# Tokens stage with the weight split inside it, late low parts, and bias product and gate turn over 128 rows

## The chip, the cores and the metric

The kernel runs on one core of one Trainium2 chip. The time is device microseconds of one execution, from the first to the last instruction with what the launch adds around them. An execution under the profiler gives the trace: the span from the first to the last instruction, and every instruction of each engine in it.

## The reference, cut to what matters

The input is 4 x 2048 tokens of 256 features, in float32. The result is x plus an attention over the normalised tokens plus a gated expert layer over the same normalised tokens.

```python
xn = layernorm(x)
q, k, v = xn @ Wq.T + bq, xn @ Wk.T + bk, xn @ Wv.T + bv          # 16 heads of 16
q_hel, k_hel = per-head product with Whel (64 x 16) + bhel, pairs normalised, reordered
attn = softmax(0.5 * q.k / 4 + 0.5 * (qn.kn) / 32)                 # 2048 x 2048 per head
x + (attn @ v) @ Wo.T + bo + shared(xn) + routed(xn)

shared = silu(X @ sW1 + sb1) @ sW2 + sb2
activation = sqrt(softplus(X @ routing_W.T + expert_bias))         # 8 experts
combine = the two largest of the 8, the others zero
routed = sum over e of combine[e] * (silu(X @ rW1[e] + rb1[e]) @ rW2[e] + rb2[e])
```

## The kernel before

There are four stages, one behind the other, each in a block of its own with all engines meeting at its end: `split_weights`, `tokens`, `attention` and `project`. They hand data on through scratch tensors in HBM.

**Products in three parts.** A float32 product is made of three float32r ones. Each operand is split into a rounded high part and a low part (the value less its high part), and high x high, high x low and low x high are summed in PSUM. `exact` (L366 to L371) does this over the two 128-row chunks of the features, six matmuls for one result; `second_layer` does it for each of the nine experts (one shared, eight routed), 27 matmuls for 128 tokens, and then adds a bias product.

**split_weights (L49 to L109)** loads all weights. VectorE makes the high and low parts of `wcat` (all first-layer weights, 256 x 1928), of `w2`, of the biases `b2` (30 rows: ten biases three times, of which one third holds low parts) and of the helical weights (98 x 4096). SyncE's queue stores the split helical weights to the scratch `WS`, once for each of the four batches (L83), and waits for those stores before the block ends.

**tokens (L112 to L599)** goes over 16 tiles of 512 tokens: a first batch of four written out, a hardware loop of two trips over a batch, and a last batch written out. In a tile t every engine has its order written by hand:

- TensorE: `project_qk(0)` and `(1)`; the four `128x264` groups for values and routing logits (VR; the third waits until VectorE has taken the first out of PSUM, L418); `project_qk(2)` and `(3)`; `second_layer` of the tile before for its four sub-tiles s, each with the bias product (L395) last, and `turn_gate(t)` (L373 to L378) between s = 2 and s = 3; then nine first-layer products of this tile, with the transposes of the next tile's tokens after the fifth.
- ScalarE: a table load (L318), `round_qk` (L289), the router's Exp and Ln, eight copies of even and odd columns (`pairs_of`, L294), a table load (L330), `copy_gate_t` (L300), then SiLU (L306) and rounding (L313) of the nine hidden tiles in turns, the last five roundings at the end of the tile.
- VectorE: `low_qk` (L479), `take_vr` (L487, L489), the router (absolute value L544, then L547 to L556, `means` of the next tile, then the ranking L565 to L573 once GpSimd's power, L265, is in), `normalise` (L467), `take_y`, `split_gate` (L500, L502), and for the hidden tiles `weigh_hid` (L509) and `low_hid` (L513), of which the last three (L591, L592) close the tile.
- SyncE's queue: a load of x, the stores of q, k and v, the gates out to `GS` and back broadcast to 128 partitions (`gate_b`, L220), sixteen stores of pairs, and the store of the tile before's result.

The queue `hid` has six slots, so SiLU of a hidden tile waits for the `low_hid` six before it. `v` and `gate_s` have two buffers.

**attention (L602 to L927)** takes the 64 heads, in a hardware loop of 30 trips of two heads with a trip's worth written out before and behind it. **project (L1157 to L1201)** divides by the softmax sums and applies Wo.

What the turn and the bias product look like before:

```python
mm = pe.matmul(ps_v[0:GB, 0, s * P:(s + 1) * P], gate[:, s].rearrange("p r e -> p (r e)"), a["ident_sb"][:, :], start=True, stop=True)
mm = pe.matmul(out, gate_s[:, j % 2, s * P:(s + 1) * P], a["b2_split"][:, :], start=False, stop=True)
```

## Time and profile before

| what | us |
|---|---|
| median of 3 runs (lowest, highest) | 4055.14 (4055.12, 4062.62) |
| the profiled execution's own time | 4063.48 |
| its span, first to last instruction | 4061.7 |
| TensorE busy (share of the span) | 3814.0 (94%) |
| VectorE busy | 2550.2 (63%) |
| ScalarE busy | 2645.9 (65%) |
| mean granted clock of TensorE, as a share of its full speed | 0.976 |

The stages lie in this order on the trace: the weight split from 0 to 44 us, the tokens from 44 to 742 us, the attention to about 3899 us, the projection to the end. In the rows below PE is TensorE's matmul, PEld its weight load, ACT ScalarE, DVE VectorE, POOL GpSimd, SPq the DMA queue of SyncE. A timeline row gives the start in us, the duration in us, engine, line, operation, what it writes and reads, how many instructions are merged into it, and in brackets the idle time of the engine just before it with what ended it.

### The profile page before, as it was taken

What the parts mean: (1) busy time and instruction counts of PE and PEld (TensorE: products, weight loads), DVE (VectorE), ACT (ScalarE), POOL (GpSimd) and SP (SyncE); (2) the same over time, 40 slices, a digit from 0 to 9 for tenths busy, and PEclk for the clock granted to TensorE, in tenths of its full rate; (3) what the DMA queues carried; (4) which work ended last, traced back from release to release, by engine and by line L of the source; (5) the groups of instructions that cost most, each with busy time, mean ns of one, the idle gap of its engine ahead of it and who ended that gap; (6) DMA issues with size and microseconds to landing.
All of it is one profiled execution on the core that took longest, in us unless ns stands there. A gap on an engine that the chain in (4) does not pass through costs nothing. (4 is left out here: it accounts for less than half of the span.)

```text
span 4061.7 us, 62930 instructions
## 1 busy us (share of the span) xinstructions
PE 3814.0 (94%) x21986; PEld 2727.2 (67%) x21986; DVE 2550.2 (63%) x3443; ACT 2645.9 (65%) x2914; POOL 107.9 (3%) x59
## 2 busy tenths in 40 slices
PE   3998999499999999999999999999999999999955
PEld 2887888366666666666666666666666666666634
DVE  4666666566666666666666666666666666666512
ACT  2555555177777777777777777777777777777720
POOL 0111111000000000000000000000000000000000
PEclk9999999699999999999999999999999999999978
DMA  5565565444454444454454445455445444545336
GB/s 192 192 196 183 181 200 176 114 106 108 111 112 103 103 111 110 108 111 106 108 114 107 103 104 115 106 110 111 105 110 114 103 103 109 112 107 111 85 112 236
DMA packets 263183, 508.35 MB, mean 125 GB/s; under 512 B 68658, under 2 KB 157520, under 8 KB 252624
## 3 DMA queue, kind: packets, MB, share of 16 engines
q1 hardware_dynamic: 254642, 498.79, 49.7%
q10 hardware_dynamic: 8448, 8.39, 0.6%
q8 instruction: 50, 0.82, 0.1%
q14 instruction: 43, 0.35, 0.0%
HBM read 188.40 MB, written 116.26 MB: 75 GB/s over the span
## 5 line engine op out<-in xcount | busy, mean ns | idle before, releaser
L784 ACT ACTIVATE sb_probs<-ps_attention 128x1024 f32<-128x1024 f32 x2048 | 1970.2, 1028 | 799.6 <-PE ps_attention L832 729.9
L832 PE MATMUL ps_attention<-sb_qa,sb_ka 128*128 128x512 f32 x4096 | 1303.1, 399 | 4.5 <-DMA sb_qb<-sb_shift_lo 4.5
L832 PE MATMUL ps_attention<-sb_qb,sb_kb 114*128 114x512 f32 x4096 | 1289.9, 396 | 0.0
L832 PEld LDWEIGHTS ps_attention<-sb_qa,sb_ka 128*128 128x128 f32 x4096 | 767.4, 190 | 280.5 <-issue 111.4
L844 PE MATMUL ps_attention<-sb_probs,sb_v_ones 128*32 128x512 f32 x8192 | 916.2, 594 | 0.0
L832 PEld LDWEIGHTS ps_attention<-sb_qb,sb_kb 114*128 114x128 f32 x4096 | 776.4, 190 | 180.8
L844 PEld LDWEIGHTS ps_attention<-sb_probs,sb_v_ones 128*32 128x32 f32 x8192 | 355.2, 110 | 450.5 <-issue 271.7
L1035 DVE COPY sb_o_sb<-ps_attention 128x512 f32<-128x512 f32 x64 | 44.2, 691 | 443.2 <-PE ps_attention L844 443.2
L943 DVE COPY sb_q_own<-ps_attention 128x512 f32<-128x512 f32 x128 | 87.9, 687 | 249.7 <-PE ps_attention L859 249.7
L370 PE MATMUL ps_tokens<-sb_xt_hi,sb_w_hi 128*128 128x512 f32 x416 | 171.4, 412 | 12.5 <-ACT sb_hid L306 7.3
L306 ACT ACTIVATE sb_hid<-ps_tokens,sb_b_sb 128x512 f32<-128x512 f32 x144 | 99.1, 688 | 122.2 <-PE ps_tokens L370 119.8
L388 PE MATMUL ps_tokens<-sb_w_hi,sb_hid_hi 128*128 128x256 f32 x576 | 167.3, 290 | 0.0
L370 PE MATMUL ps_tokens<-sb_xt_hi,sb_w_lo 128*128 128x512 f32 x416 | 167.2, 402 | 0.0
L370 PE MATMUL ps_tokens<-sb_xt_lo,sb_w_hi 128*128 128x512 f32 x416 | 167.0, 401 | 0.0
L995 DVE TENSOR_REDUCE sb_row_max<-ps_attention 128x8 f32<-128x1024 f32 x128 | 150.8, 1219 | 22.4 <-PE ps_attention L877 22.4
L392 PE MATMUL ps_tokens<-sb_w_hi,sb_hid_lo 128*128 128x256 f32 x576 | 162.5, 282 | 0.8 <-DVE sb_hid_lo L513 0.8
L389 PE MATMUL ps_tokens<-sb_w_lo,sb_hid_hi 128*128 128x256 f32 x576 | 161.9, 281 | 0.0
L1174 PE MATMUL ps_project<-sb_wo,sb_normed 128*128 128x256 f32 x256 | 81.9, 490 | 78.1 <-DVE sb_normed L1190 78.1
L859 PE MATMUL ps_attention<-sb_q_src,sb_hel_w 98*128 98x512 f32 x256 | 104.6, 409 | 41.0 <-DMA sb_q_src<-QE 15.8
L943 DVE COPY sb_q_mate<-ps_attention 128x512 f32<-128x512 f32 x128 | 88.5, 691 | 85.8 <-PE ps_attention L859 85.8
L877 PEld LDWEIGHTS ps_attention<-sb_kb,sb_qb 48*128 48x128 f32 x1024 | 120.5, 190 | 23.5 <-issue 23.5
L1007 DVE TENSOR_SCALAR sb_shift_hi<-ps_attention 16x128 fp32r<-16x128 f32 x64 | 17.9, 279 | 185.3 <-PE ps_attention L885 185.3
(130 smaller groups left out, 4270.4 us busy)
## 6 DMA issues: line engine op xcount, KB each, us to landing
sb_ka<-sb_k_high SPq DMA_DIRECT2D x256, 256.0 KB, 4.4
sb_gate_b<-GS SPq DMA_DIRECT2D x32, 1024.0 KB, 6.9
sb_qa<-sb_q_high SPq DMA_DIRECT2D x128, 256.0 KB, 3.5
sb_qa<-sb_q_low SPq DMA_DIRECT2D x128, 256.0 KB, 4.7
sb_qb<-sb_q_high SPq DMA_DIRECT2D x128, 256.0 KB, 5.4
sb_kb<-sb_k_low SPq DMA_DIRECT2D x128, 256.0 KB, 5.5
sb_q_src<-QE SPq DMA_DIRECT2D x128, 128.0 KB, 5.4
sb_k_src<-KE SPq DMA_DIRECT2D x128, 128.0 KB, 2.5
```

The costliest lines, as they stand in the source:

```text
L306: act.activation(hid[:, (j * NX + e) % RING, :], ps_a[:, e % 2, :], ACT.Silu, bias=a["b1_sb"][:, e:e + 1]).then_inc(silu_done, 1)
L370: mm = pe.matmul(out, lhs[l](c), rhs[r](c), start=(k == 0), stop=(k == len(terms) - 1))
L388: pe.matmul(out, hid_hi[:, e, s * P:(s + 1) * P], w2_hi[:, e, :], start=(e == 0), stop=False)
L389: pe.matmul(out, hid_hi[:, e, s * P:(s + 1) * P], w2_lo[:, e, :], start=False, stop=False)
L392: pe.matmul(out, hid_lo[:, e, s * P:(s + 1) * P], w2_hi[:, e, :], start=False, stop=False)
L784: act.activation(probs[:, tb % GROUP, half * HALF:(half + 1) * HALF], ps_s[:, BUF[k], :], ACT.Exp, scale=0.125).then_inc(exp_done, 1)
L832: mm = pe.matmul(ps_s[:, BUF[k], c * 512:(c + 1) * 512], rows[K][s][0:depth, tb * P:(tb + 1) * P], rows[Q][s][0:depth, at:at + 512], start ...
L844: mm = pe.matmul(ps_o[32 * c:32 * c + 32, :], v_ones[:, s, tb, :], probs[:, tb % GROUP, c * 512:(c + 1) * 512], start=(tb == 0), stop=(tb ...
L859: pe.matmul(ps_h, hel_w[:, mine, :], src[w][:, chunk * 512:(chunk + 1) * 512], start=True, stop=True).then_inc(hel_ready, 1)
L877: mm = pe.matmul(ps_s[:, SPARE[part], r * P:(r + 1) * P], q[:, blk * P:(blk + 1) * P], sample, start=True, stop=True)
L943: dve.tensor_copy(dst[:, chunk * 512:(chunk + 1) * 512], ps_h).then_inc(hel_out, 1)
L995: dve.tensor_reduce(row_max[:, 0, part * half:(part + 1) * half], ps_s[:, SPARE[part], :].rearrange("p (r t) -> p r t", r=half), AX.X, ALU ...
```

## The change

- `split_weights` and its block are gone. The tokens stage loads x first, then the identity and `wcat` in two parts (`W_PARTS`: columns 0 to 776, and the nine first-layer matrices). ScalarE makes the high parts (`round_w`), VectorE the low parts (`low_w`). `w2` and `b2` are split by VectorE in tile 0 (`split_w2`, behind `means`). The raw weights lie in buffers that the stage uses later (`pairs`, `gate_b`, `y`), so that their first users wait for the split.
- The helical weights are split in four chunks, one in each tile of the first batch (`split_hel`), loaded at the tile's start and stored to `WS` at its end by SyncE's queue (`load_hel`, `store_hel`).
- The last three `low_hid` of a tile (`LATE_LOWS`) move from its end to behind the absolute value of the router in the next tile.
- The bias product comes first in each sub-tile (`bias`), and takes 128 rows: `gate_s` and `b2_split` are 128 partitions, with zeros below the 30. `turn_gate` turns 128 columns (`gate` is 128 wide, filled with ones) instead of 30, and stands behind the bias product of s = 3 and ahead of that sub-tile's 27 matmuls.
- `v` and `gate_s` have one buffer each; the projection's two semaphores for its loads become one.

```diff
-def split_weights(nc, a):
...
+        HEL_CHUNK = H * 2 * P // TILES
+        W_PARTS = ((0, W1_COL), (W1_COL, WCOLS))
...
+        gate = sb("gate", [P, SUB, P])
+        gate_parts = gate[:, :, 0:GB].rearrange("p s (r e) -> p s r e", r=3)
...
+        gate_s = sb("gate_s", [P, TOK], F32R)
...
+        w_raw = pairs[:, :, :, :, :].rearrange("p r m o t -> p (r m o t)")[:, 0:EC * WCOLS].rearrange("p (c n) -> p c n", c=EC)
+        w2_raw = gate_b[:, :, :].rearrange("p e t -> p (e t)")[:, 0:NX * E].rearrange("p (e n) -> p e n", e=NX)
+        b2_raw = y[0:GB, 0, :]
+        b2_rounded = y[0:GB, 1, :].bitcast(F32R)
+        hel = sb("hel", [GROWS, HEL_CHUNK], F32R)
+        hel_rounded = xn[0:GROWS, :, :].rearrange("p s e -> p (s e)").bitcast(F32R)
...
+                def load_hel(j):
+                    wait(sp, hel_out, j * B * 16)
+                    sp.dma_start(hel[:, :].bitcast(F32), a["hel_w"][:, j * HEL_CHUNK:(j + 1) * HEL_CHUNK]).then_inc(hel_in, 16)
+
+                def store_hel(j):
+                    sp.wait_ge(hel_split_ready, j + 1)
+                    heads = H // TILES
+                    for b in range(B):
+                        sp.dma_start(a["WS"][b * H + j * heads:b * H + (j + 1) * heads].rearrange("h k n -> k h n"),
+                                     hel[:, :].bitcast(F32).rearrange("k (h n) -> k h n", h=heads)).then_inc(hel_out, 16)
+
+                load_x(0, 0)
+                sp.dma_start(a["ident_sb"][:, :], a["ident"]).then_inc(ident_in, 16)
+                for part, (lo, hi) in enumerate(W_PARTS):
+                    sp.dma_start(w_raw[:, :, lo:hi], a["wcat"].rearrange("(c p) n -> p c n", p=P)[:, :, lo:hi]).then_inc(w_in[part], 16)
+                    if part == 0:
+                        sp.dma_start(a["bqk_sb"][:, :], a["bqk"]).then_inc(bias_in, 16)
+                        sp.dma_start(a["bvr_sb"][:, :], a["bvr"].partition_broadcast(P)).then_inc(bias_in, 16)
+                load_x(1, 1)
+                sp.dma_start(a["b1_sb"][:, :], a["b1"]).then_inc(late_in, 16)
+                sp.dma_start(w2_raw, a["w2"]).then_inc(late_in, 16)
+                sp.dma_start(b2_raw, a["b2"]).then_inc(late_in, 16)
+                sp.dma_start(a["low_gate"][:, :], a["low_b2"]).then_inc(late_in, 16)
+                sp.dma_start(a["earlier_sb"][:, :], a["earlier"].partition_broadcast(P)).then_inc(late_in, 16)
+                sp.dma_start(low_row[:, :], a["low_row"]).then_inc(hel_in, 16)
...
+                        if first:
+                            load_hel(j)
...
+                        if first and j == 0:
+                            sp.wait_ge(w_lo_ready, 3)
...
+                        if first:
+                            store_hel(j)
...
+                def round_w(part):
+                    lo, hi = W_PARTS[part]
+                    act.wait_ge(w_in[part], 16)
+                    for c in range(EC):
+                        last = act.activation(a["w_hi"][:, c, lo:hi], w_raw[:, c, lo:hi], ACT.Copy)
+                    last.then_inc(w_hi_ready, 1)
+
+                round_w(0)
                 round_xt(0, 0)
+                round_w(1)
+                act.wait_ge(bias_in, 32)
...
+                        mm = pe.matmul(ps_v[:, 0, s * P:(s + 1) * P], gate[:, s, :], a["ident_sb"][:, :], start=True, stop=True)
...
+                def bias(t, s):
+
+                    if s == 0:
+                        pe.wait_ge(gate_s_ready, t + 1)
                     if s % 2 == 0:
                         wait(pe, y_ready, 2 * t - 1 + s // 2)
+                    pe.matmul(ps_y[:, s // 2, (s % 2) * E:(s % 2 + 1) * E], gate_s[:, s * P:(s + 1) * P], a["b2_split"][:, :],
+                              start=True, stop=False)
+
+                def second_layer(t, s):
+
+                    out = ps_y[:, s // 2, (s % 2) * E:(s % 2 + 1) * E]
                     for e in range(NX):
                         if s == 0:
                             pe.wait_ge(hid_hi_ready, t * NX + e + 1)
-                        pe.matmul(out, hid_hi[:, e, s * P:(s + 1) * P], w2_hi[:, e, :], start=(e == 0), stop=False)
+                        pe.matmul(out, hid_hi[:, e, s * P:(s + 1) * P], w2_hi[:, e, :], start=False, stop=False)
                         pe.matmul(out, hid_hi[:, e, s * P:(s + 1) * P], w2_lo[:, e, :], start=False, stop=False)
                         if s == 0:
                             pe.wait_ge(hid_lo_ready, t * NX + e + 1)
-                        pe.matmul(out, hid_lo[:, e, s * P:(s + 1) * P], w2_hi[:, e, :], start=False, stop=False)
-                    if s == 0:
-                        pe.wait_ge(gate_s_ready, t + 1)
-                    mm = pe.matmul(out, gate_s[:, j % 2, s * P:(s + 1) * P], a["b2_split"][:, :], start=False, stop=True)
+                        mm = pe.matmul(out, hid_lo[:, e, s * P:(s + 1) * P], w2_hi[:, e, :], start=False, stop=(e == NX - 1))
                     if s % 2:
...
                         if not start:
                             for s in range(SUB):
-                                second_layer(t - 1, j - 1, s)
-                                if s == 2:
+                                bias(t - 1, s)
+                                if s == SUB - 1:
                                     turn_gate(t)
+                                second_layer(t - 1, s)
...
+                def low_w(part):
+                    lo, hi = W_PARTS[part]
+                    dve.wait_ge(w_hi_ready, part + 1)
+                    for c in range(EC):
+                        last = dve.tensor_tensor(a["w_lo"][:, c, lo:hi], w_raw[:, c, lo:hi], a["w_hi"][:, c, lo:hi].bitcast(F32), ALU.subtract)
+                    last.then_inc(w_lo_ready, 1)
+
+                def split_w2():
+                    dve.wait_ge(late_in, LATE_IN)
+                    dve.tensor_copy(a["w2_hi"][:, :, :], w2_raw)
+                    dve.tensor_copy(b2_rounded, b2_raw).then_inc(w2_hi_ready, 1)
+                    dve.wait_ge(w2_hi_ready, 1)
+                    dve.tensor_tensor(a["w2_lo"][:, :, :], w2_raw, a["w2_hi"][:, :, :].bitcast(F32), ALU.subtract)
+                    dve.scalar_tensor_tensor(out=a["b2_split"][0:GB, :], in0=b2_rounded.bitcast(F32), scalar=a["low_gate"][:, 1:2],
+                                             in1=b2_raw, op0=ALU.mult, op1=ALU.add).then_inc(w_lo_ready, 1)
+
+                def split_hel(j):
+                    dve.wait_ge(hel_in, (j + 2) * 16)
+                    dve.tensor_copy(hel_rounded, hel[:, :].bitcast(F32)).then_inc(hel_rounded_ready, 1)
+                    dve.wait_ge(hel_rounded_ready, j + 1)
+                    dve.scalar_tensor_tensor(out=hel[:, :], in0=hel_rounded.bitcast(F32), scalar=low_row[:, 0:1],
+                                             in1=hel[:, :].bitcast(F32), op0=ALU.mult, op1=ALU.add).then_inc(hel_split_ready, 1)
...
                 normalise(0, 0, 0)
+                low_w(0)
                 low_xt(0, 0)
+                low_w(1)
+                dve.wait_ge(bias_in, 32)
...
+                        if not (first and j == 0):
+                            for e in range(NX - LATE_LOWS, NX):
+                                low_hid(t - 1, j - 1, e)
...
+                        if first and j == 0:
+                            split_w2()
...
+                        if first:
+                            dve.wait_ge(xt_ready, t + 1)
+                            split_hel(j)
+                            dve.wait_ge(hel_split_ready, j + 1)
...
-                        for e in range(NX - 3, NX):
-                            low_hid(t, j, e)
...
-        split_weights(nc, a)
```

## Rows read from the trace of the kernel before

**Rows 1.** Busy time by stretch: busy us and instructions by engine, granted clock, DMA share, GB/s.

```profile
0.00:44.00 44.00, 0.00 (x0) 0.00 (x0) 17.57 (x10) 0.00 (x0) 0.20 (x4) 1.00 0.78 260
480.00:520.00 40.00, 37.67 (x223) 32.97 (x223) 24.72 (x62) 21.11 (x34) 6.68 (x3) 0.96 0.60 191
1400.00:2000.00 600.00, 600.00 (x3517) 409.78 (x3516) 401.89 (x462) 441.32 (x453) 0.00 (x0) 1.00 0.48 108
```

**Rows 2.** Timeline of the first 58 us, all engines.

```profile
19.12 15.27 SPq L83 DMA_DIRECT2D WS<-sb_hel_split  x4
...
23.89 1.35 DVE L104 CAST sb_w_hi<-sb_w_raw 128x2304 fp32r<-128x2304 f32 x1
...
27.94 0.47 DVE L108 SCALAR_TENSOR_TENSOR sb_b_split<-sb_b_rounded,sb_low_gate,sb_b_raw 30x256 fp32r<-30x256 f32 x1
...
44.06 1.51 SPq L190 DMA_DIRECT2D sb_x<-x  x3
...
48.27 1.40 DVE L456 BATCH_NORM_STATS2 sb_stats<-sb_x 128x6 f32<-128x256 f32 x4 [19.86 <-DMA sb_x<-x]
...
57.43 0.77 PE L370 MATMUL ps_tokens<-sb_xt_hi,sb_w_hi 128*128 128x512 f32 x1 [2.46 <-DVE sb_xt_lo L473]
```

**Rows 3.** Timeline of TensorE in tile 10: a bias product, and the turn of the gates.

```profile
495.91 0.28 PE L392 MATMUL ps_tokens<-sb_w_hi,sb_hid_lo 128*128 128x256 f32 x1
496.12 0.38 PE L395 MATMUL ps_tokens<-sb_b_split,sb_gate_s 30*128 30x256 f32 x1
496.43 0.39 PE L388 MATMUL ps_tokens<-sb_w_hi,sb_hid_hi 128*128 128x256 f32 x1
496.65 0.27 PE L389 MATMUL ps_tokens<-sb_w_lo,sb_hid_hi 128*128 128x256 f32 x1
496.76 0.28 PE L392 MATMUL ps_tokens<-sb_w_hi,sb_hid_lo 128*128 128x256 f32 x1
...
500.14 1.06 PE L377 MATMUL ps_tokens<-sb_ident,sb_gate 128*30 128x128 f32 x8
501.12 0.39 PE L388 MATMUL ps_tokens<-sb_w_hi,sb_hid_hi 128*128 128x256 f32 x1
```

**Rows 4.** Timeline of TensorE around eight turns of 128 columns, in tile 1.

```profile
131.82 1.04 PE L361 MATMUL ps_tokens<-sb_ident,sb_xn 128*128 128x128 f32 x8
132.62 0.48 PE L370 MATMUL ps_tokens<-sb_xt_hi,sb_w_hi 128*128 128x512 f32 x1
```

**Rows 5.** Timeline, three engines, around TensorE's wait in the VR products of tile 10.

```profile
477.48 2.70 ACT L313 ACTIVATE sb_hid_hi<-sb_hid 128x512 fp32r<-128x512 f32 x5
480.19 1.28 ACT L318 ACT_TABLE_LOAD   x1
...
479.34 2.49 DVE L513 TENSOR_TENSOR sb_hid_lo<-sb_hid,sb_hid_hi 128x512 fp32r<-128x512 f32 x4
482.21 0.75 DVE L479 SCALAR_TENSOR_TENSOR sb_qk_lo<-ps_tokens,sb_bqk_sb,sb_qk_hi 128x512 fp32r<-128x512 f32 x1 [0.38 <-ACT sb_qk_hi L289]
...
483.42 0.59 PE L370 MATMUL ps_tokens<-sb_w_hi,sb_xt_hi 128*128 128x264 f32 x1 [2.33 <-DVE sb_logit L489]
```

**Rows 6.** Who waited for whom on TensorE, 57 to 735 us: total, times, longest.

```profile
PE ps_tokens L370 <- DVE sb_logit L489: 39.5, 15, 4.7
```

**Rows 7.** Timeline of VectorE in tile 10, from the router to the gates.

```profile
487.56 0.18 DVE L547 TENSOR_SCALAR sb_one_ex<-sb_ex 128x32 f32<-128x32 f32 x1 [0.37 <-ACT sb_ex L322]
...
488.66 0.75 DVE L479 SCALAR_TENSOR_TENSOR sb_qk_lo<-ps_tokens,sb_bqk_sb,sb_qk_hi 128x512 fp32r<-128x512 f32 x1 [0.31 <-ACT sb_qk_hi L289]
...
495.72 0.43 DVE L565 TENSOR_TENSOR sb_above<-sb_active 128x256 f32<-128x256 f32 x1 [3.15 <-POOL sb_active L265]
...
497.88 0.40 DVE L573 SCALAR_TENSOR_TENSOR sb_gate<-sb_rank,sb_active 128x32 f32<-128x32 f32 x3
```

**Rows 8.** Timeline at the token loop's jump back, TensorE and ScalarE.

```profile
387.84 0.77 PE L370 MATMUL ps_tokens<-sb_xt_hi,sb_w_hi 128*128 128x512 f32 x1 [2.52 <-issue]
...
395.26 1.28 ACT L318 ACT_TABLE_LOAD   x1 [6.63 <-issue]
```

More of the change, by code:

```diff
@@ L332, in batch @@
                             copy_gate_t(t)
+                        if first and j == 0:
+                            act.wait_ge(late_in, LATE_IN)
                         silu(t, j, 0)
@@ L597, in _ @@
                 batch(B - 1, False, True)
+                for e in range(NX - LATE_LOWS, NX):
+                    low_hid(T - 1, TILES - 1, e)
                 take_y(T - 1, (TILES - 1) % 4, 0)
```

120 lines of the change are left out of this document (35 added, 85 removed).

## The prediction

> **What bounds the kernel now.** I read the stretches of busy time first, to see which engine sets the end of each stage. In the first 44 us TensorE runs nothing and VectorE 17.57 us: the weight split has the chip to itself. In the tokens TensorE is busy 37.67 of 40 us, in the attention 600 of 600, at a granted clock of 1.00 [rows 1]. So two kinds of time can be won: the opening stretch without TensorE, and TensorE's own time or waits in the tokens. The attention isn't touched.
>
> Second I read the timeline of the opening. VectorE is done with its split at 28.4 us; what holds the block until 44.06 is the queue's four stores of the helical weights, issued from 19.12 us on. Only then is x loaded; VectorE has it 4.21 us later, and the first real product starts at 57.43 us, 13.37 us behind the load [rows 2].
>
> Third, TensorE inside one tile. Two things are to be seen. Around each bias product of 30 rows the matmuls, else 0.11 to 0.12 us apart, stand 0.21, 0.31 and 0.22 us apart: 0.74 us from 495.91 to 496.65 where three steps of 0.12 would be 0.36 [rows 3]. And in the VR products TensorE waits 2.33 us for VectorE's logits [rows 5], 39.5 us in 15 waits over the stage [rows 6].
>
> **Part 1, the split inside the tokens.** Removed: the opening block. The first product then comes 13.37 us behind the start of the load of x, as now, if the weights don't come later than the tokens. I add 0.7 us of start-up, an estimate, since nothing but issuing lies ahead: 14.1 us, against 57.43, a gain of 43.3. Check of the cover: ahead of the first columns of wcat lie x (512 KB), the identity (64 KB) and they themselves 776 KB, 1.35 MB; at the opening's mean of 260 GB/s [rows 1] that is 5.2 us, landed by about 8 us. ScalarE rounds 2 x 776 columns at its 0.54 us for 512 (five in 2.70 us [rows 5]), 1.6 us, done near 9.6; VectorE's low parts at 0.62 us for 512 (four in 2.49), 1.9 us. Both fit before the transposed tokens are ready to be rounded, near 12 (most of the 13.37 us behind the load). The second part (1152 KB more, and some 130 KB of biases) lands near 11.5 us; its rounding takes 2.4 us and its low parts 2.8, between ScalarE's rounding of the tokens and its first high part of q, which needs six matmuls to be over first. I take nothing for it. If the loads ran at 200 GB/s instead, the second part would come about 3 us late: bounds 40 and 44.
>
> Moved to tile 0: the split of w2 and b2, 23.89 to 28.41, 4.5 us on VectorE [rows 2]. It lies where VectorE waits 3.15 us for GpSimd's power [rows 7], so the gates of tile 0 come 1.4 us later. In tile 0 the turn stands behind five first-layer products, with more room than the 1.86 us of a steady tile (below). Nothing. Moved to tiles 0 to 3: a quarter each of the helical split, by VectorE's 0.62 us for 512 two passes over 1024 columns, 2.5 us, ahead of `normalise`. The tokens so made are wanted by TensorE only behind all 108 matmuls of the second layer and five first-layer products. Nothing. Queue: four stores and one load a tile. The 6.3 MB took 24.9 us in the opening (19.12 to 44.06), a quarter is 6.2 us; the queue waits for them at the next tile's start, with the stores of q, k and v behind it, and the gates' store, wanted some 17 us behind the VR products (483.42 to 500.14 [rows 3, 5]). I take nothing for it, bound 6.2 us in each of three tiles, 19 us. If that cover is gone, the gates' broadcast and the weighing come late.
>
> **Part 2, bias product and turn over 128 rows.** A bias product of the shape of its neighbours should take one step of 0.12 us, saving 0.38 us each. That is my reading of the rows: the cost sits at the change of shape, before and after, not in the 30 rows themselves. The turn now takes 0.98 us from its start to the next product; eight turns of 128 columns take 0.80 us [rows 3, 4]. So 4 x 0.38 plus about 0.1 is 1.6 us per tile, in 15 tiles, and 1.5 us for the last four products behind the loop, where nothing but TensorE is left. Bounds: 0 (only the 30 rows' own shape matters little) and 1.7. The Trainium skill speaks against it: "TensorE: Matmul & The Clock Gate", section LDWEIGHTS, says that a 32 x 128 weight load costs the same as 128 x 128, so the rows matter nothing; by that the part would be worth 0 and the sum 43. The Trainium skill's "TensorEngine Tiling (Array Packing)", Key Properties, says that changing the tiling mode drains the array; by that the 0.38 us goes, and the trace agrees with that one (0.21 and 0.31 us beside a 30-row product).
>
> **Part 3, the late low parts.** They leave the end of the tile: three of 0.62 us, 1.9 us [rows 5]. But VectorE isn't what is late there: it has finished them at 481.83 and waits 0.38 us for ScalarE's high part of q, which stands behind five roundings (2.70 us) and a table load (1.28 us) [rows 5]. The third VR group is released by VectorE after that. ScalarE's row is not changed, so I expect TensorE's wait of 2.33 us to stay as it is: gain 0. What they cost at their new place: 1.87 us on VectorE behind the absolute value, in which 0.37 us of waiting for Exp and 0.31 us for the third high part are absorbed [rows 7]; the power, the ranking and the gates come 1.2 us later. Before, the gates were ready at 498.28 and turned at 500.14, 1.86 us of room [rows 3, 7]. The turn now comes earlier too: three bias products of 0.50 us make way for four of 0.12, 1.0 us. 1.2 + 1.0 - 1.86 is 0.34, with the waking 0.4 us: TensorE waits for the gates in each tile. The next matmuls of s = 3 are queued behind that wait. The products that read the late low parts (s = 0) need the first of the three 18 steps, 2.1 us, after their start, which VectorE makes. So 1.6 - 0.4 = 1.2 us per tile. Bounds: 1.6 (no wait) and 0.5 (a wait of the full 1.1 us, if more of the 1.87 shows).
>
> One buffer for v and for the split gates: their last readers (a store issued early in the tile before, and the fourth bias product, ahead of the turn) are long done. The projection's one semaphore waits for the same loads. Both nothing. The jump back of the token loop (2.52 and 6.63 us of issue [rows 8]) stays.
>
> **Sum.** 43.3 + 15 x 1.2 + 1.5 = 62.8 us. The profiled execution of before took 4063.48 us; by its rows the changed one would take 4000.7. The median of the runs is 8.3 us lower, 4055.14, and I forecast against that: 4055.1 - 62.8 = 3992.3, so 3992 us.
>
> **Rivals.**
> - *Rows matter nothing.* The 0.38 us belongs to the place, not to the shape, or comes back at another switch. For it: the fp32r and fp32 forms next to each other at the turn also differ in pace. Against: the other 27 products of a sub-tile, all of one shape, keep 0.12 us. It gives 43.3, so 4012. 6%.
> - *The VR wait goes.* If the end of VectorE's tile were what releases it, 15 x 2.33 = 35 us more, 3957. For it: the chain of waits names VectorE 15 times [rows 6]. Against: the 0.38 us for ScalarE just ahead [rows 5]. 6%.
> - *The queue holds the first batch.* The helical stores are as serial there as in the opening, 24.9 us back: 4017. For it: 15.27 us for the issue of four such stores [rows 2]. Against: they have a quarter of the size and most of a tile. 6%.
> - *Slower: code loading at the attention's jumps.* The program is laid out anew, and the attention's loop jumps back 29 times. The token loop's jump costs TensorE 2.52 us [rows 8]; the attention shows no such gap now, busy 600 of 600 us [rows 1]. If each jump cost TensorE as much, 29 x 2.52 = 73 us: 4065. It decides from 62.8 / 29 = 2.2 us a jump. 2%.
> - That the change doesn't do what it says holds for its late low parts, in my forecast already.
>
> **How the numbers follow.** My forecast has 80%, with a range of its own: the start 40 to 44, a tile 0.5 to 1.6, the end 1.1 to 1.5, so 49 to 70 us, 3985 to 4006; runs of one kernel differ by 7.5 us, so 3978 to 4010. The range for 8 in 10 reaches to the first rival at 4012, and leaves the two outer ends: 3977 to 4013. A measurement of this kernel tells 0.2% (8 us) from no change. Faster by more needs over 8 of the 62.8 us: all cases but the last, and some loss for what I haven't thought of: 0.96; within 0.2% 0.02; slower 0.02.
>
> **What would show it.** In the profile of the changed kernel: the first product of shape 128x512 at 13 to 17 us; the bias products 0.12 us from both neighbours; the turn 0.8 to 0.9 us long; a wait of TensorE for the gates of 0.2 to 0.6 us in 15 tiles; the wait for the logits still near 2.3 us; VectorE waiting about 2.3 us (0.38 + 1.9) for the first high part of q; each tile about 1.2 us shorter. I am wrong if the wait for the logits shrinks, if the bias products keep their gaps, or if the start of the first product lies beyond 20 us.

## The result and the profile after

The changed kernel took **4006.6 us** (median of 4 runs, 4005.36 to 4012.16) against 4056.19 us for the kernel before on the same chip (4 runs, 4055.12 to 4062.62): a ratio of **0.9877**, 95% interval 0.986 to 0.9894, 49.6 us faster. The forecast was 3992.0 with a range of 3977 to 4013: the right side and inside the range, with 14.6 us of the gain not there.

First the head of the page of the changed kernel's profile: span and instructions, busy time, and two of its rows in 40 slices.

```profile
span 4005.0 us, 62953 instructions
...
PE 3796.5 (95%) x21986; PEld 2727.0 (68%) x21986; DVE 2545.9 (64%) x3449; ACT 2651.5 (66%) x2918; POOL 110.1 (3%) x61
...
PE   7899998599999999999999999999999999999956
...
PEclk9999999799999999999999999999999999999978
```

TensorE is busy 95% of the span, and the opening stretch without it is short. Its timeline shows the first real product, and around a turn of the gates in the token loop the bias product and the turn:

```profile
14.14 0.77 PE L368 MATMUL ps_tokens<-sb_xt_hi,sb_w_hi 128*128 128x512 f32 x1 [2.42 <-DVE sb_xt_lo L483]
...
451.34 0.29 PE L397 MATMUL ps_tokens<-sb_w_hi,sb_hid_lo 128*128 128x256 f32 x1
451.46 0.28 PE L384 MATMUL ps_tokens<-sb_b_split,sb_gate_s 128*128 128x256 f32 x1
451.58 1.05 PE L375 MATMUL ps_tokens<-sb_ident,sb_gate 128*128 128x128 f32 x8
452.39 0.36 PE L393 MATMUL ps_tokens<-sb_w_hi,sb_hid_hi 128*128 128x256 f32 x1
452.59 0.28 PE L394 MATMUL ps_tokens<-sb_w_lo,sb_hid_hi 128*128 128x256 f32 x1
```

The first product comes at 14.14 us (57.43 in [rows 2], forecast 14.1). The bias product stands 0.12 us from both neighbours (0.21 and 0.31 in [rows 3]), and the turn 0.81 us from the next product (0.98). All three are as forecast. (In 12 of the 15 turns behind tile 0 the turn stands 0.12 us behind the bias product; in the others, 0.21 to 0.39.) Then who waited for whom on TensorE, in the tokens:

```profile
PE ps_tokens L368 <- DVE sb_logit L499: 43.1, 15, 5.5
...
PE ps_tokens L368 <- ACT sb_hid L299: 8.4, 3, 4.2
PE ps_tokens L368 <- DVE sb_xt_lo L483: 2.4, 1, 2.4
PE ps_tokens L368 <- issue: 2.1, 1, 2.1
```

From tile 5 on the wait for the logits is 2.33 us, as before (2.02 at the jump back); in tiles 1 to 4 it has grown (up to 5.5 us), so that the total is 43.1 us for 39.5 [rows 6]. TensorE's 2.1 us of issue at the jump (2.52 in [rows 8]) stayed. The wait for the gates that the forecast had in 15 tiles isn't there.

To see where 50 us came from I took both kernels again on one chip (the two repeats below; spans 4055.1 and 4005.1 us) and cut each token stage at VectorE's absolute value of the logits, which runs once a tile. The rows of the two kernels (times of one: shortest, median, longest in ns; first and last of 16):

```profile
L544 DVE SCALAR_TENSOR_TENSOR sb_absl<-sb_logit x16: 191/193/197, 66.3 to 686.4; 128x32 f32<-128x32 f32 x16
```

```profile
L577 DVE SCALAR_TENSOR_TENSOR sb_absl<-sb_logit x16: 191/193/195, 23.0 to 641.2; 128x32 f32<-128x32 f32 x16
```

The starts of these 16 instructions give the lengths of the tiles, and from them the account. Tile 0 has no second layer to run (that of a tile runs in the next one), so the 15 tiles of the forecast are tiles 1 to 14 and the last one, which lies behind the last start: its 1.2 us stand there beside the 1.5 for the end.

| stretch | before, us | changed, us | difference | forecast |
|---|---|---|---|---|
| up to the first one | 66.25 | 22.97 | -43.3 | -43.3 |
| tile 0 | 38.84 | 40.08 | +1.2 | 0 |
| tiles 1 to 4 | 165.39 | 173.48 | +8.1 | -4.8 |
| the tile with the jump back (7) | 47.94 | 42.17 | -5.8 | -1.2 |
| the nine others up to 14 | 368.02 | 362.49 | -5.5 | -10.8 |
| behind the last one | 3368.7 | 3363.9 | -4.7 | -2.7 |
| sum | 4055.1 | 4005.1 | -50.0 | -62.8 |

So three sizes are off: the first batch loses time, each later tile gains half of what it should, and the jump back gains without being forecast to. (The 1.2 us of tile 0 were 0.3 in the changed kernel's first profile.) The experiments take them one by one.

Tiles 1 to 4 of the changed kernel, in the profile first taken: the queue of SyncE in tile 1, and VectorE where it multiplies by the gates.

```profile
55.67 4.47 SPq L156 DMA_DIRECT2D WS<-sb_hel  x4
60.18 1.80 SPq L142 DMA_DIRECT2D sb_x<-x  x1
66.88 0.34 SPq L150 DMA_DIRECT2D sb_hel<-hel_w  x1
67.26 0.61 SPq L187 DMA_DIRECT2D QS<-sb_qk_hi  x1
...
80.09 1.36 SPq L196 DMA_DIRECT2D GS<-sb_gate_t  x1
85.51 0.82 SPq L199 DMA_DIRECT2D sb_gate_b<-GS  x2
...
90.44 1.90 DVE L519 TENSOR_TENSOR sb_hid<-sb_hid,sb_gate_b 128x512 f32<-128x512 f32 x3 [6.65 <-DMA sb_gate_b<-GS]
```

The queue is idle from 61.98 to 66.88 us, until the helical stores of the tile before have landed; then it works through the stores of q, k and v. ScalarE had the turned gates ready at 77.67 us, the queue stores them at 80.09, and from there to the first product with the gates it takes 10.4 us. VectorE stands 6.65 us. The same queue in tile 1 of the kernel before, first profile:

```profile
112.40 1.35 SPq L210 DMA_DIRECT2D KS<-sb_qk_lo  x1
121.79 0.30 SPq L217 DMA_DIRECT2D GS<-sb_gate_t  x1
```

There the stores of q, k and v start at 101.14 us, 4.8 us ahead of the absolute value, and end at 113.75, 8.0 us before the gates' store. In the changed kernel they start 4.4 us behind the absolute value, so these 8.0 us of room are used up and the gates' store is 2.4 us late.

In the later tiles (here tile 11) TensorE does this behind its wait for the logits:

```profile
475.82 0.39 PE L368 MATMUL ps_tokens<-sb_w_hi,sb_xt_hi 128*128 128x264 f32 x1 [2.33 <-DVE sb_logit L499]
...
477.11 0.39 PE L368 MATMUL ps_tokens<-sb_w_hi,sb_xt_lo 128*128 128x264 f32 x1
...
479.03 0.63 PE L368 MATMUL ps_tokens<-sb_xt_lo,sb_w_hi 128*128 128x512 f32 x1
479.46 0.63 PE L368 MATMUL ps_tokens<-sb_xt_hi,sb_w_hi 128*128 128x512 f32 x1
...
480.66 0.39 PE L368 MATMUL ps_tokens<-sb_xt_hi,sb_w_hi 128*128 128x512 f32 x1
480.89 0.39 PE L368 MATMUL ps_tokens<-sb_xt_hi,sb_w_lo 128*128 128x512 f32 x1
```

Products of 128x512 follow each other at 0.43 us instead of 0.23: a stretch of some 3 us at the lower clock (1.2 GHz), 1.5 us behind the 2.33 us of waiting. In the kernel before such a stretch comes in about one tile of three (a tile of 41.55 us where its neighbours take 40.6), now in every tile but that of the jump.

### The profile page after: what moved, and what is told of

Same layout as the page of the kernel before. It is cut to its first block and busy times, and to the rows that moved or that the text cites. A ratio compares the mean times of both kernels' runs of the same rounds, so it can differ in the third digit from the quotient of the medians.

```text
span 4005.0 us, 62953 instructions
## 1 busy us (share of the span) xinstructions
PE 3796.5 (95%) x21986; PEld 2727.0 (68%) x21986; DVE 2545.9 (64%) x3449; ACT 2651.5 (66%) x2918; POOL 110.1 (3%) x61
## 5 line engine op out<-in xcount | busy, mean ns | idle before, releaser
L901 PE MATMUL ps_attention<-sb_q_src,sb_hel_w 98*128 98x512 f32 x256 | 104.6, 408 | 41.3 <-DMA sb_q_src<-QE 16.0
```

Source lines behind the costliest of these rows:

```text
L901: pe.matmul(ps_h, hel_w[:, mine, :], src[w][:, chunk * 512:(chunk + 1) * 512], start=True, stop=True).then_inc(hel_ready, 1)
```

## The experiments

All ratios are to the kernel before on the same chip, with the 95% interval. "Tiles 10 to 13" is four tiles behind the jump back (two of the loop, two of the last batch), taken by the row of busy time by stretch.

**The two repeats.** The kernel before and the changed kernel once more, unedited, for the account above.

> The kernel before as it is, profiled once more. Its first profile lay 7 us above its median and showed a tile 7.7 us too long at the token loop's jump back. Theory (that stall differs from run to run, and was in the profiled execution and not in the median, so the sum made against the profile holds against the median only less those 7 us): a profile at 4055 to 4058 us has a tile of 41 to 44 us there. Rival (the stall is a constant of the kernel's layout, and the 7 us are elsewhere): the tile at the jump again 48 us whatever the time.

4056.36 us, ratio 0.9994 (0.9985 to 1.0004). The jump's tile took 47.94 us, 48.28 in the first profile: it isn't what makes one run of before longer than another.

> The changed kernel as it is, once more, beside the other three on one chip: 4003 to 4012. It is the base that the two edits below are held against, and shows whether e1 (4009.3), which was to be faster, and e3 (4013.0) really differ from it or lie within what one kernel does from chip to chip.

4007.04 us, ratio 0.9872 (0.9855 to 0.9888).

**The helical load later in the queue** (tiles 1 to 4).

```diff
-                        if first:
+                        if first and j == 0:
                             load_hel(j)
...
+                        if first and j > 0:
+                            load_hel(j)
                         sp.wait_ge(gate_t_out, t + 1)
```

> The changed kernel with the load of the next helical chunk moved behind the stores of k in SyncE's queue (tiles 1 to 3), so that the wait for the helical stores no longer stands ahead of the stores of q. Theory (the queue holds the first batch: in tile 1 the queue waits until 66.9 us, the gates' store goes out 2.4 us late and the broadcast lands 6.65 us late): tiles 1 to 3 shorten by 5 to 8 us together, total 3999 to 4002. Rival (not the order of the queue but the 1.6 MB of each tile's helical stores, which lie ahead in the DMA rings whatever the order): tiles 1 to 3 keep 44.6, 42.9 and 41.4 us within 0.5 us each, total 4005 to 4007. Either way tile 4 keeps its 44.2 us, as there no load waits.

4009.28 us, ratio 0.9885 (0.9868 to 0.9901): neither the expected 3999 to 4002 nor the rival's tiles. Tiles 1 to 4 took 174.3 us (173.5 in the changed kernel): the queue no longer waits ahead of q, k and v, and nothing is won. In its place VectorE waited 30.1 us in three waits for the chunk that now comes later, and TensorE 16.3 us in four waits for the normalised tokens, 9.9 us of it the start's. The stores of q, k and v began 0.6 us ahead of the absolute value of tile 1, but took 15.1 us (12.7 in the repeat of the changed kernel), and the gates' store went out at 16.0 us behind it, for 17.0. So the run took one delay out and put another in: moving the load is no cure, but whether the queue's wait costs is left open by it.

**Store and split in idle time.** The chunk's stores go behind the stores of k, VectorE's split of the chunk into its wait for the power.

```diff
+                        if first:
+                            store_hel(j)
                         sp.wait_ge(gate_t_out, t + 1)
...
-                        if first:
-                            store_hel(j)
                         if not (first and j == 0):
                             store_y(t - 1)
...
                             split_w2()
+                        if first:
+                            dve.wait_ge(xt_ready, t + 1)
+                            split_hel(j)
+                            dve.wait_ge(hel_split_ready, j + 1)
...
-                        if first:
-                            dve.wait_ge(xt_ready, t + 1)
-                            split_hel(j)
-                            dve.wait_ge(hel_split_ready, j + 1)
```

> The changed kernel with the helical parts split in VectorE's wait for the power and stored behind the stores of k, where the DMA engines were near idle, instead of at the tile's end; the load of the next chunk stays at the tile's start. Theory (the 1.6 MB of stores delays what is queued behind it: the gates and their broadcast, so tiles 1 to 4 take 173 us instead of about 161): tiles 1 to 4 take 160 to 166 us, total 7 to 13 us below the changed kernel. Rival (what lengthens these tiles is the added traffic itself, wherever it lies, or VectorE's added work): less than 4 us.

4000.45 us, ratio 0.9857 (0.984 to 0.9873). Tiles 1 to 4: 167.0 us, 6.5 less than in the changed kernel's repeat, two of them still 43.88 and 41.98. A part of the loss, not all, and just short of what was expected (166 at most).

**The copies later.** WS holds the helical weights four times. Here one copy is stored in the first batch, and the other three are made from it in the first tile of the last batch.

```diff
-                    for b in range(B):
+                    for b in range(1):
                         sp.dma_start(a["WS"][b * H + j * heads...
...
+                        if last and j == 0:
+                            sp.wait_ge(hel_out, TILES * 16)
+                            for c in range(1, B):
+                                sp.dma_start(a["WS"][c * H:(c + 1) * H], a["WS"][0:H]).then_inc(hel_out, 16)
```

> In the first batch each chunk of the helical weights is stored once instead of four times (1.57 MB instead of 6.3); the three other copies are made from the first one in memory, in the last batch, where the queue has little to do. If the bytes of the stores lengthen tiles 1 to 4 (173.5 us in the second run of the changed kernel), these come to 163 to 167 us, the run to 3997 to 4001 if the copies in the last batch hide, and to about 4004 if they cost half of it there. Rival: the helical split on VectorE and the order of the queue's work are what costs, not the bytes. Then tiles 1 to 4 stay at 171 us or more and the run at 4005 to 4009.

4003.71 us, ratio 0.9859 (0.9843 to 0.9876). Busy time by stretch, tiles 1 to 4 and tile 12 of this kernel:

```profile
61.71:222.82 161.11, 151.60 (x920) 135.34 (x919) 109.25 (x258) 91.30 (x144) 26.71 (x12) 0.97 0.67 215
506.43:553.69 47.26, 40.67 (x233) 35.94 (x232) 25.87 (x63) 22.92 (x36) 6.67 (x3) 0.90 0.69 228
```

and the same two stretches of the changed kernel, second profile:

```profile
63.05:236.53 173.48, 153.96 (x920) 137.57 (x920) 108.22 (x258) 91.72 (x144) 26.70 (x12) 0.93 0.70 223
521.17:561.18 40.01, 37.68 (x229) 33.89 (x228) 26.15 (x64) 22.77 (x36) 6.68 (x3) 0.96 0.64 202
```

Tiles 1 to 4 came down by 12.4 us to 161.1, the length of any four later tiles and less than the 163 to 167 expected, with the split on VectorE and the order of the queue unchanged. So **the three extra copies (1.18 MB and three issues a tile) are the whole loss of tiles 1 to 4**. Bytes and issues went together, so the run doesn't part them. TensorE's idle time (length less busy time) fell by 10.0 of the 12.4 us, its busy time, at a granted clock of 0.97 for 0.93, by the other 2.4. The idle time is mostly its wait for the logits in these tiles, first the changed kernel's repeat, then the one with one copy:

```profile
PE ps_tokens L368 <- DVE sb_logit L499: 17.9, 4, 5.3
```

```profile
PE ps_tokens L372 <- DVE sb_logit L503: 9.3, 4, 2.3
```

The queue's wait for the store ahead of the next load is as long as it was (12.8 us in three waits, 10.7 in the repeat), but it ends sooner. The stores of q, k and v begin 1.0 us behind the absolute value of tile 1 for 4.3, take about 13 us in both kernels, and the gates' store goes out at 14.4 us for 17.0. Summed over the four tiles that store goes out 9.8 us sooner, and the time from it to VectorE's first product with the gates is 6.8 us shorter (10.1 us in tile 1 and 10.4 in tile 4; with one copy 9.8 and 6.2). Both are parts of the loss: the late start of the stores of q, k and v, and a slower way for the gates behind it.

The copies aren't free where they went either: tile 12 grew by 7.3 us, since the queue's stores of v and k stand behind the copies:

```profile
506.42 6.14 SPq L195 DMA_DIRECT2D VS<-sb_v  x1
512.61 11.56 SPq L191 DMA_DIRECT2D KS<-sb_qk_hi  x1
...
526.96 1.46 SPq L200 DMA_DIRECT2D GS<-sb_gate_t  x1
...
537.77 1.90 DVE L523 TENSOR_TENSOR sb_hid<-sb_hid,sb_gate_b 128x512 f32<-128x512 f32 x3 [10.00 <-DMA sb_gate_b<-GS]
```

The same chain as in tile 1, the gates' store late and VectorE waiting 10 us, made at will by putting the bytes in front of it.

**Bias products and turn back to 30.**

```diff
-                        mm = pe.matmul(ps_v[:, 0, s * P:(s + 1) * P], gate[:, s, :], ...
+                        mm = pe.matmul(ps_v[0:GB, 0, s * P:(s + 1) * P], gate[:, s, 0:GB], ...
...
-                    pe.matmul(ps_y[...], gate_s[:, s * P:(s + 1) * P], a["b2_split"][:, :],
+                    pe.matmul(ps_y[...], gate_s[0:GB, s * P:(s + 1) * P], a["b2_split"][0:GB, :],
```

> The changed kernel with the bias product of 30 rows and the turn of 30 columns again, both at their new places. Theory (the change of shape costs TensorE 0.38 us at each bias product): gaps of 0.2 and 0.3 us come back on both sides of each of the 64 bias products, total 18 to 26 us slower than the changed kernel, 4025 to 4032. Rival (the row count matters nothing, the place did it): within 3 us of the changed kernel's 4006.6.

4018.53 us, ratio 0.9903 (0.9886 to 0.9919): 11.9 us slower than the changed kernel (4006.6), not 18 to 26. From the second layer's first product in a tile to the next product of the first layer it is 15.86 us instead of 14.32, near the 1.6 us of the forecast; but the low stretches are back to one tile of three.

**Bias products alone.** The kernel before with its bias products over 128 rows and nothing else of the change.

```diff
-        gate_s = sb("gate_s", [GB, 2, TOK], F32R)
+        gate_s = sb("gate_s", [P, 2, TOK], F32R)
...
+                pool.memset(gate_s[:, :, :].bitcast(F32), 0.0)
...
-                                ("b2_split", [B2_ROWS, E], F32R), ...
+                                ("b2_split", [P, E], F32R), ...
```

> The kernel before with its bias products alone over 128 rows (the turn stays at 30 columns, the rest of the change is left out). By the cost at the change of shape 4 x 0.38 = 1.5 us a tile go: 24 us, so 4032, if the low clock stays in one tile of three. If, as the changed kernel showed, a shorter second layer brings the low clock into each tile, about half of it is given back: 4040 to 4046. Rival: the rows matter nothing, and the bias products keep their gaps of 0.2 to 0.3 us: 4056.

4048.39 us, ratio 0.9976 (0.9966 to 0.9986): 9.8 us faster than before (4058.16 there), a little less than the 12 to 18 expected, and of 24 us that four products' gaps in 16 tiles make. The stretch of the second layer named above is 14.47 us in its tiles and 15.71 in those of before, 1.24 us less and not 4 x 0.38: the third bias product of before stood right beside the turn of 30 columns, and that side is still paid, and the last one's 0.10 us falls on the first-layer product behind the stretch (0.34 us to its successor instead of 0.23). The low stretch is in each of its tiles behind tile 0, and its jump's tile took 48.02 us.

**The turn alone.** The changed kernel with only the turn back to 30 columns (the first line of the diff above).

> The changed kernel with only the turn of the gates back to 30 columns; the bias products stay at 128 rows. The turn took 0.98 us with 30 columns before and four products' share of about 0.1 us was costed to its width: from 4007 to 4008 or 4009, which this can hardly tell from nothing; the trace tells it by the time from the turn's start to the next product. Rival: the turn's width carries a switch of its own on both sides, as the bias product did, 0.4 us or more a tile: 4013 or more.

4011.06 us, ratio 0.9878 (0.9861 to 0.9894), 4.0 us above the changed kernel's repeat and between the expected 4009 and the rival's 4013; the two intervals overlap, so the times don't settle it. The timeline does:

```profile
497.03 0.28 PE L384 MATMUL ps_tokens<-sb_b_split,sb_gate_s 128*128 128x256 f32 x1
497.24 1.06 PE L375 MATMUL ps_tokens<-sb_ident,sb_gate 128*30 128x128 f32 x8
498.22 0.38 PE L393 MATMUL ps_tokens<-sb_w_hi,sb_hid_hi 128*128 128x256 f32 x1
498.44 0.28 PE L394 MATMUL ps_tokens<-sb_w_lo,sb_hid_hi 128*128 128x256 f32 x1
```

From the product before the turn to the second one behind it it is 1.41 us here and 1.13 (451.46 to 452.59) in the changed kernel. The turn's width is worth 0.28 us a tile, not the 0.1 of the forecast: 0.09 us ahead of the turn, 0.17 from its start to the next product, 0.02 behind. (Tiles 10 to 13 took 163.75 us, 0.67 a tile more than in the changed kernel's repeat. TensorE's idle time is the same, 9.6 us in both; its granted clock is 0.96 for 0.97, which over a tile of 41 us makes some 0.4 us, by my estimate the rest.)

**The low parts back at the end of the tile.**

```diff
-                        if not (first and j == 0):
-                            for e in range(NX - LATE_LOWS, NX):
-                                low_hid(t - 1, j - 1, e)
...
+                        for e in range(NX - LATE_LOWS, NX):
+                            low_hid(t, j, e)
```

> The changed kernel with the last three low parts at the end of the tile again. Theory (ScalarE, not VectorE, sets TensorE's wait in the VR products, so the late low parts gain nothing and only push the gates 1.2 us back): the wait stays at 2.33 us in the tiles of the loop, the gates are ready 11.2 us behind the absolute value instead of 12.3, the total is 0 to 6 us below the changed kernel, 4001 to 4007. Rival (the late low parts shorten the wait): it grows by up to 1.9 us per tile, total 4010 to 4035.

4013.01 us, ratio 0.9891 (0.9874 to 0.9907), where 4001 to 4007 was expected. The wait for the logits is 2.33 us with and without them, and the nine tiles of the table took 362.35 us (362.49). What the median is higher by lies in the tile of the jump (43.61, 42.17) and can't be told from nothing by the intervals.

**The table load later.** ScalarE's load goes behind its first two high parts.

```diff
-                        act.preload_act_table_set(LN_SET)
                         round_qk(t, 0)
                         round_qk(t, 1)
+                        act.preload_act_table_set(LN_SET)
```

> The changed kernel with ScalarE's table load for Exp and Ln moved from ahead of the first high part of q to behind the second. Theory (the wait in the VR products ends with ScalarE's chain of roundings, table load and first high part): the wait falls from 2.33 to about 1.05 us in each tile, 15 x 1.28 = 19 us off, and the low clock behind it may go as well; total 3982 to 3990. Rival (VectorE's own order sets it): the wait stays above 2 us, total within 3 us of 4006.6.

3983.8 us, ratio 0.9821 (0.9805 to 0.9838), the largest effect of one edit. The timeline of ScalarE and TensorE in tile 11:

```profile
457.28 2.70 ACT L306 ACTIVATE sb_hid_hi<-sb_hid 128x512 fp32r<-128x512 f32 x5
459.89 1.25 ACT L282 ACTIVATE sb_qk_hi<-ps_tokens,sb_bqk_sb 128x512 fp32r<-128x512 f32 x2
461.15 1.28 ACT L313 ACT_TABLE_LOAD   x1
...
461.80 0.39 PE L368 MATMUL ps_tokens<-sb_w_hi,sb_xt_hi 128*128 128x264 f32 x1 [0.91 <-DVE sb_logit L499]
```

The wait fell from 2.33 to 0.91 us, by a little more than the load's 1.28: ScalarE's chain sets it, as the forecast read from the 0.38 us that VectorE waits for it [rows 5]. And the low stretch is gone from tiles 5, 6 and 8 to 14. That makes the clock measurable. Busy time by stretch over tiles 10 to 13, first the table load later, then the changed kernel, then the bias products alone; and for before the same four tiles:

```profile
426.48:578.11 151.63, 147.72 (x922) 131.59 (x921) 104.59 (x253) 90.78 (x144) 26.70 (x12) 1.00 0.62 207
```

```profile
438.52:599.81 161.29, 151.74 (x921) 135.50 (x920) 104.83 (x252) 91.16 (x144) 26.71 (x12) 0.97 0.62 194
```

```profile
477.63:639.29 161.66, 152.13 (x920) 135.03 (x919) 105.43 (x252) 91.09 (x144) 26.71 (x12) 0.96 0.62 194
```

```profile
487.00:650.52 163.52, 153.98 (x922) 133.58 (x921) 105.35 (x252) 90.96 (x144) 26.70 (x12) 0.99 0.61 190
```

The columns are the length, then busy time of TensorE, its loads, VectorE, ScalarE and GpSimd, then the granted clock. TensorE's idle time is 9.5 us in the last three, four waits of 2.33 and little else: no wait for the gates, no gain from the low parts. Its busy time at full clock is 147.7; the changed kernel spends 4.0 us more on the same products, 1.0 us a tile, at a clock of 0.97. Before has one tile of the four with it (41.55 against 40.6, 1.0 us, 0.24 a tile). So, net of a small wait for the gates that this kernel has (below), the shapes took (153.98 - 0.97 - 147.72) / 4 = 1.3 us a tile out, and the clock gave back 1.0 - 0.24 = 0.76: 0.56 us is left, the (163.52 - 161.29) / 4 that was measured.

**All together.** The store and split in idle time, the table load later, and ScalarE's last three roundings behind its second high part (the low parts that read them are late already, so they allow it).

```diff
...
-                        act.preload_act_table_set(LN_SET)
                         round_qk(t, 0)
                         round_qk(t, 1)
+                        if not (first and j == 0):
+                            for e in range(NX - LATE_LOWS, NX):
+                                round_hid(t - 1, j - 1, e)
+                        act.preload_act_table_set(LN_SET)
...
```

> e6 with ScalarE's table load behind the second high part of q (e4's edit) and with ScalarE's last three roundings of a tile moved behind it too, so that only two roundings stand ahead of the first high part of q. Theory (the wait in the VR products is ScalarE's chain, 0.91 us left of it after e4, and three roundings are 1.6 us): the wait goes to 0 to 0.3 us, tiles of 37.0 us in the loop against 40.2, total 3955 to 3965. Rival (the roundings come back ahead of Exp and push the gates, as the late low parts do): tiles of 37.9 us as in e4, total 3970 to 3977.

3969.05 us, ratio 0.9775 (0.9759 to 0.9792), above the 3955 to 3965 expected, since tiles 1 to 3 stayed at 41.3 to 43.9 us. No wait for the logits and no low stretch in tiles 4 to 6 and 8 to 14, which take 37.1 us. Here the late low parts may pay for the first time: the low parts read the roundings, so these could not move without them; no run tries one without the other. Tiles 1 to 4 took 165.7 us.

The last run is this kernel with the copies made later as well, the edit shown above.

> The version with the chunk's store and split moved, the table load and three roundings later (3969.1 us), with the copies of the helical weights made in the last batch as well. Its tiles 1 to 3 took 41.25, 43.87 and 43.40 us where its other tiles take 37.1. If it is the bytes that cost there, they come to 37 to 39 and the run to 3952 to 3960. Rival: the late broadcast of the gates has another reason, tiles 1 to 3 stay above 41, and the run at 3966 to 3972.

**3964.88 us**, ratio 0.9764 (0.9748 to 0.978): the best version, 93 us below before and 42 below the changed kernel. Tiles 1 to 3 came to the 37 to 39 us expected, the run not to 3952 to 3960. Tiles 1 to 4, busy time by stretch:

```profile
59.12:211.75 152.63, 149.12 (x922) 132.72 (x921) 108.49 (x258) 91.07 (x144) 26.92 (x12) 0.99 0.70 224
```

13.1 us less than without the copies moved, 8.8 us of it given back in tile 12 (45.83 us for 36.99).

## Why the prediction was right, and where it missed

**Part 1, the start: right.** 43.3 us forecast, 43.28 measured; the first product at 14.14 us. The loads of the weights did fit beside those of the tokens.

**Part 1, the queue: the step that failed.** The prediction took the helical stores at nothing, with a bound of 19 us for three tiles that wait 6.2 us each, on the ground that the gates' store is wanted only 17 us behind the VR products. The loss was 8.1 us in tiles 1 to 4, where 4.8 of gain were forecast; with the three copies taken away it is gone whole (161.1 us). Two things were left out. First, the stores of q, k and v have to pass within those 17 us, and they take 12.6: in tile 1 of before the room is 8.0 us. In the changed kernel they start 4.4 us behind the absolute value where they started 4.8 ahead, and the gates' store goes out 2.4, 2.2, 1.2 and 3.2 us after ScalarE had the gates, where before and with one copy it is 0.3 at most. Second, the way behind that store got slower: to VectorE's first product with the gates it is 9.5 to 10.4 us, 6.8 to 6.9 in before. So that product starts 26.2 to 28.2 us behind the absolute value in these tiles, 21.6 to 22.5 in before's repeat and 21.4 to 24.2 with one copy. A rival had the stores cost the opening's full 24.9 us; it was half of that (12.4 us).

**Part 2, the shapes: mechanism right, a term missing.** The gaps went as read. Two terms were a little off, and nearly cancel: the four bias products bring 1.34 us a tile (the 1.24 above and 0.10 on the product behind) and not 1.5, since one of them shared a change of shape with the turn; and the turn's width brings more than 0.1 (the prediction's own rows have 0.98 us less 0.80). Together the second layer went from 15.71 to 14.32 us, with the 0.10 behind it 1.5 us for the 1.6 of the forecast. What the sum lacked was the clock: 0.76 us of that went to a low stretch that now follows TensorE's wait in every tile instead of one of three. The bias products alone show it too: 9.8 us of 24.

The Trainium skill's "TensorE: Matmul & The Clock Gate", section LDWEIGHTS, has a 32 x 128 weight load cost the same as 128 x 128. For the load itself the trace agrees: 181 ns for 30 rows, 188 for 128. What was drawn from it in the prediction, that the rows matter nothing, doesn't hold: 0.38 us at a bias product and 11.9 us for the whole kernel. The rule of "TensorEngine Tiling (Array Packing)" in the Trainium skill, Key Properties, that changing the tiling mode drains the array, is the one with which the trace agrees: the time stands ahead of and behind the product (0.21 and 0.31 us). That a product of 30 rows is another mode is my reading; no run shows it by itself.

**Part 3, the late low parts: right in the main.** The wait for the logits stayed 2.33 us from tile 5 on, gain 0, and VectorE waits up to 2.2 us for the first high part of q, 2.3 forecast. The gates came 1.1 us later (11.2 to 12.3 us behind the absolute value), 1.2 forecast. But TensorE's wait for them, 0.4 us a tile, isn't there. The low stretch lies partly behind the absolute value and makes TensorE itself late: its turn starts 12.3 to 13.6 us behind it in tiles 9 to 14, where the gates are ready at 12.3 to 12.4. Where the low stretch is gone, in the kernel with the table load later, a small wait shows: in eight of those nine tiles the turn starts 0.19 to 0.28 us after the bias product instead of 0.12 (0.39 in the one behind the jump), and takes 0.91 us instead of 0.81, some 0.2 us a tile. So the forecast's 1.2 us a tile would have come out near 1.3 at full clock; the 0.6 measured is that less the clock.

**The jump back: a gain not forecast.** 5.8 us, 4.6 more than forecast. The prediction had the 2.52 us of TensorE and the 6.63 us of ScalarE stay [rows 8]. TensorE's stayed, ScalarE's didn't. The repeat of before, then that of the changed kernel:

```profile
393.10 1.28 ACT L318 ACT_TABLE_LOAD   x1 [6.54 <-issue]
...
396.33 0.46 PE L370 MATMUL ps_tokens<-sb_w_hi,sb_xt_hi 128*128 128x264 f32 x1 [5.11 <-DVE sb_logit L489]
```

```profile
351.29 1.28 ACT L311 ACT_TABLE_LOAD   x1
...
356.52 0.39 PE L368 MATMUL ps_tokens<-sb_w_hi,sb_xt_hi 128*128 128x264 f32 x1 [2.31 <-DVE sb_logit L499]
```

ScalarE's 6.54 us are gone (VectorE has 4.19 us of issue there instead), and TensorE's wait for the logits is 2.8 us shorter. The other 2.9 us are TensorE's busy time, 38.01 us for 40.90 at a granted clock of 0.98 for 0.93, 1.4 of them the shapes. The tile takes 41.4 to 43.6 us in the eleven profiles of the changed kernel and of those built on it, none with ScalarE's stall, and 47.9 to 48.3 us in the three of before and of the one built on it, all with it (6.4 to 6.6 us). It is neither the bias products (48.02 with them alone) nor the turn (43.00 without it) nor the low parts (43.61 without them) nor the table load. What takes ScalarE's stall away, the layout of the program or the opening block that is no longer there, wasn't tried apart: **that cause stays open**. So does that of 3 us in the last stage, where TensorE waits 77.7 us for the heads instead of 80.6; over all profiles this wait runs from 76.7 to 82.6 us in no order that follows the edits.

**Code loading in the attention** cost nothing: in 2400 us of it TensorE is busy all 2400, before and after.

So 3992 was 14.6 us too low: against the forecast terms, 14.1 us lost in the first five tiles and 5.3 in the nine others, 4.6 won back at the jump and 2.0 behind the last start, 12.8 in all. The gain by medians is 0.4 us less than by these profiles, and the median of before is 1.1 us higher with its fourth run than the one that the forecast started from; the last 0.3 us is its rounding to 3992.

## What to carry to other kernels

When work is moved to where its engine has room, add up the latencies of whoever shares its queue, and ask which short transfer, behind them in the queue, somebody waits for: of a weight stored four times, three copies took 12.4 us in one place and 7.3 in another. Count, too, what the queue has to issue within the room that a short transfer has: 17 us of it were 8. A gain inside TensorE's stretch isn't a gain of the same size as long as a wait lies close by, since the clock may take half of it; removing the wait first pays twice (2.33 to 0.91 us, and 1.0 us of low clock a tile). And look at what stands ahead of the late engine: here a table load of 1.28 us stood in front of two roundings that don't need it, worth some 23 us, twice what the wider shapes brought.

## What the runs showed of the hardware that wasn't expected

- A low stretch (0.43 us a product of 128x512 instead of 0.23, for some 3 us) followed a wait of 2.33 us in one tile of three with the kernel before, and in nearly every tile once the second layer was 1.2 to 1.4 us shorter. With a wait of 0.91 us it didn't come in the nine tiles that have no other wait.
- A change of shape costs TensorE time ahead of and behind it, in rows as in columns: 0.38 us around a product of 30 rows, 0.28 us around a turn of 30 columns. Where the two stood side by side, the side between them was paid once (the four bias products brought 1.34 us a tile and not 4 x 0.38).
- DRAM to DRAM copies of 4.7 MB slow down the stores behind them in the queue: one of v took 6.14 us to issue, one of k 11.56; in the same tile of the changed kernel they took 0.72 and 3.91.
- At a loop's jump back one engine's stall can be the one that counts: with ScalarE's 6.5 us of issue TensorE's next wait for the logits was 5.11 us, with VectorE's 4.2 us in its place the usual 2.31.
